# Top scores of eight attention heads on one core of Trainium2: twelve of the marking steps on GpSimd, the eighth head through TensorE, and V projected after the last pushes

**Profiler page.** How to read it: one execution, slowest core, us unless ns; L and a number is a source line. 1 busy time by engine, 2 the same in 40 slices (tenths; PEclk the granted TensorE clock), 3 DMA queues, 4 the chain that set the end, 5 groups by cost and what they waited for, 6 DMA issues and landing times.

```text
span 138.0 us, 1957 instructions; the slowest of 8 cores (135.9 to 138.0 us)
## 1 busy us (share of the span) xinstructions
PE 118.4 (86%) x621; PEld 66.6 (48%) x621; DVE 96.8 (70%) x257; ACT 81.5 (59%) x185; POOL 51.7 (37%) x94
## 2 busy tenths in 40 slices
PE   7999997969799997999986795999979979897730
PEld 2325783648363466643442242445645755665320
DVE  1503499999626417899899988889533399999551
ACT  3035989999266513998699932145520879891000
POOL 2576000679991060467868970000001000760010
PEclk9999999999985799999999779779999999999965
DMA  3999200000000000000000000000000000000000
GB/s 86 198 279 272 67 0 0 7 0 0 5 0 0 0 0 0 5 0 0 0 0 0 0 0 5 2 0 5 0 5 0 0 0 0 0 5 0 0 0 19
DMA packets 763, 3.31 MB, mean 24 GB/s; under 512 B 112, under 2 KB 176, under 8 KB 624
## 3 DMA queue, kind: packets, MB, share of 16 engines
q1 hardware_dynamic: 752, 3.18, 9.3%
HBM read 3.11 MB, written 0.07 MB: 23 GB/s over the span
## 4 chain that ended last, share of the span: by engine, by line
PE 44%; DVE 25%; ACT 13%; issue 12%; POOL 3%; DVEq 0%; POOLq 0%; ACTq 0%
PE psum L437 11%; DVE state_all L1058 10%; PE psum L633 5%; ACT prob L904 3%; PE psum L678 3%; PE psum L621 3%; PE psum L643 3%; DVE psum L1077 3%; ACT decay L843 2%; DVE read_all L1166 2%; PE psum L698 2%; PE psum L611 2%; ACT above L918 2%; DVE read_all L1063 2%; ACT L818 2%
## 5 line engine op out<-in xcount | busy, mean ns | idle before, releaser
L437 PE MATMUL psum<-zeros 128*128 128x512 bf16 x79 | 25.0, 461 | 0.0
L516 PE MATMUL psum<-read_all,table_mid 128*128 128x256 f32 x64 | 16.2, 391 | 2.2 <-DVE read_all L1063 1.7
L307 POOL TENSOR_TENSOR gn_rs<-gn_var,neg_half 64x1 f32<-64x1 f32 x4 | 2.2, 552 | 42.3 <-DVE gn_var L1025 42.3
L1132 DVE MAX8 top<-psum 128x8 f32<-128x256 f32 x44 | 15.9, 419 | 1.4 <-PE psum L643 1.2
L633 PE MATMUL psum<-zeros 128*128 128x512 bf16 x49 | 14.9, 403 | 0.0
L843 ACT ACTIVATE decay<-minus_dt,rate 128x255 f32<-128x255 f32 x32 | 13.8, 499 | 1.4 <-DVE minus_dt L1052 1.3
L516 PEld LDWEIGHTS psum<-read_all,table_mid 128*128 128x128 f32 x64 | 11.3, 189 | 5.7 <-DVE read_all L1063 3.2
L437 PEld LDWEIGHTS psum<-zeros 128*128 128x128 bf16 x79 | 8.0, 112 | 11.9 <-issue 7.8
L313 POOL TENSOR_TENSOR state_all<-dtu,b_copy 128x1024 f32<-128x1024 f32 x2 | 4.7, 2360 | 23.5 <-ACT b_copy L850 23.5
L918 ACT ACTIVATE above<-attn,neg_top 128x256 bf16<-128x256 f32 x30 | 13.3, 510 | 0.0
L1058 DVE TENSOR_TENSOR_SCAN state_all<-decay,state_all 128x512 f32<-128x512 f32 (+1 forms) x6 | 9.5, 1575 | 0.4 <-ACT decay L843 0.4
(11 more groups left out here) (261 smaller groups left out, 242.1 us busy)
## 6 DMA issues: line engine op xcount, KB each, us to landing
table_late<-in_late SPq DMA_DIRECT2D x1, 1200.0 KB, 12.5
table_mid<-in_mid SPq DMA_DIRECT2D x1, 749.5 KB, 7.0
table_early<-in_early SPq DMA_DIRECT2D x1, 401.0 KB, 3.3
rows<-in_rows SPq DMA_DIRECT2D x1, 352.0 KB, 12.9
rows<-in_rows SPq DMA_DIRECT2D x1, 208.0 KB, 12.8
table_first<-in_first SPq DMA_DIRECT2D x1, 128.5 KB, 2.7
out<-out_sb SPq DMA_DIRECT2D x1, 64.0 KB, 2.0
```

The source lines that it names most:

```text
L437: pe.matmul(bank(k, P, 512), zeros[:, 0:P], zeros[:], start=True, stop=True)
L516: ins = pe.matmul(bank(MAMBA_BANK["y"]), W["ident"], read[g][:, j, :], start=False, stop=(g == NCH - 1 and j == PER - 1))
L1132: dve.max(top[:, t, taken], source).then_inc(AT["best"], 1)
```

**Timings so far.**

| what | value |
|---|---|
| time, median of 3 | 139.97 us (139.83 to 140.11) |
| profiled execution, its own time | 139.81 us |
| its span on the slowest core (core 4) | 138.0 us |
| busy: TensorE, VectorE, ScalarE, GpSimd | 86%, 70%, 59%, 37% |
| MAX8 on PSUM, 128x256 (L1132) | 44, mean 419 ns |
| ScalarE relu, 128x256 (L918) | 30, mean 510 ns |
| GpSimd clip, 128x256 (L330) and subtract, 128x512 (L336) | 12, mean 473 ns; 6, mean 1042 ns |
| filler matmul, 128x512 bf16 (L633) | 49, mean 403 ns |
| VectorE, first MAX8 to last MAX8 | from 54.10 to 88.97 us |
| first transpose of the masked heads (L678) | 93.22 us |
| granted clock of TensorE, 53 to 75 us | 1.00 |

**Reference program.**

```python
x = x + L0(gn(x))     # layer norm, a small Mamba per 16 channels, a two-layer MLP with GELU, a 1x1 convolution, SiLU
x = x + L1(gn(x))     # attention with a learned top-k
x = x + L2(gn(x))     # Mamba over 64 channels
x = x + L3(gn(x))     # channel gates

# L1, 8 heads of 8 channels, n = 256 positions
q, k, v = split(conv3x3_depthwise(conv1x1(x)))
attn = q @ k.T * scale                              # 8 x 256 x 256
prob = softmax(attn)
entropy = -(prob * log(clip(prob, 1e-12))).sum(-1).mean(-1)
keep = ceil((sigmoid(mlp(entropy)) * 0.9 + 0.1) * n)   # one number for each head
kth  = sort_descending(attn)[..., keep - 1]
out  = softmax(where(attn >= kth, attn, -inf)) @ v
```

**Patch.**

- All eight heads are peeled (`PEELED = 8`): the MATCH_REPLACE8 of the eighth head are gone, and TensorE pushes 24 times (head and round) in place of 21.
- GpSimd computes 12 of the 24 marks in place of 6 of 21, in one pass, max and then subtract, straight to bf16, with three buffers in place of two. ScalarE has 12 in place of 15, in another order among its copies and exponentials.
- The filler matmuls of the pushes change from 22, 14 and 13 in the three rounds to 20, 8 and 8. V is projected after the last push, and `values` is waited for only ahead of the transposes.
- The weights that were folded together at the end of L0 (fc2 with the 1x1 convolution, the bias of fc1, the dt weights of L2) are computed elsewhere: the first two inside the scan, the last one in the attention's start. In L0's end stand 5 fillers in place of those matmuls and one filler, and 2 fillers between fc1 and L597. The kernel starts with 8 fillers in place of 7.

```diff
-PEELED = 7
-FILL = ((5, 5, 5, 5, 0, 1, 1), (2, 2, 2, 2, 2, 2, 2), (2, 2, 2, 2, 2, 2, 1))
+PEELED = 8
+FILL = ((5, 3, 2, 2, 2, 2, 2, 2), (1, 1, 1, 1, 1, 1, 1, 1), (1, 1, 1, 1, 1, 1, 1, 1))
-POOL_ABOVE = ((0, 2), (0, 5), (1, 1), (1, 3), (1, 5), (2, 1))
-V_AFTER = (3, 3, 4, 4, 5, 6)
+POOL_ABOVE = ((0, 2), (0, 3), (0, 5), (0, 6), (1, 0), (1, 2), (1, 3), (1, 5), (1, 7), (2, 0), (2, 2), (2, 4))
+POOL_RING = 3
...
             for i, t in enumerate(tiles_of(h)):
-                pool.tensor_scalar(clip[:, i, :], attn[:, t, :], HIGHEST, top[:, t, last:last + 1], ALU.min,
-                                   ALU.max).then_inc(AT["clip"], 1)
...
-            pool.tensor_tensor(above_pool[:, n % 2], clip[:], top[:, QT * h:QT * h + QT, last:last + 1].to_broadcast([P, QT, L]),
-                               ALU.subtract).then_inc(AT["above_pool"], 1)
+                pool.tensor_scalar(above_pool[:, n % POOL_RING, i, :], attn[:, t, :], top[:, t, last:last + 1],
+                                   top[:, t, last:last + 1], ALU.max, ALU.subtract).then_inc(AT["above_pool"], 1)
...
             pe.matmul(bank(1, 64), W["mean16"], sq[:], start=True, stop=True).then_inc(LN["b"]["var"], 1)
-            combine_mlp_pe(pe)
-            keep_warm(pe, 5, 1)
+            keep_warm(pe, 5, 5)
             pe.wait_ge(LN["b"]["norm"], 1)
             for k in range(2):
                 pe.matmul(bank(2 + k), W[("fc1a", "fc1b")[k]], norm[:], start=True, stop=True).then_inc(fc1_ps, 1)
-            pe.matmul(bank(0, P, P), W["l2_wx_dt"], W["l2_wdt"], start=True, stop=True).then_inc(combined_ps, 1)
-            pe.wait_ge(combined_sb, 2)
+            keep_warm(pe, 5, 2)
...
-            for _ in range(7):
+            for _ in range(8):
                 pe.matmul(bank(5, P, 512), ones[:, 0:P], ones, start=True, stop=True)
...
             for k in range(PEELED):
                 push_pe(pe, 0, k)
-                if k == V_AFTER[0]:
-                    pe.wait_ge(AT["scores"], HEADS)
-                for step in range(TAP_STEPS):
-                    if V_AFTER[step] == k:
-                        ins = project(pe, bank(V_BANK, 64), slice(P, 192), step)
-                        if step == TAP_STEPS - 1:
-                            ins.then_inc(AT["v_ps"], 1)
...
             for k in range(PEELED):
                 push_pe(pe, 2, k)
-            pe.wait_ge(AT["values"], 1)
-            for k in range(POOL_HEADS):
+            pe.wait_ge(AT["best"], best_count(3, 0))
+            for step in range(TAP_STEPS):
+                ins = project(pe, bank(V_BANK, 64), slice(P, 192), step)
+            ins.then_inc(AT["v_ps"], 1)
+            pe.wait_ge(AT["best"], best_count(3, 1))
+            for k in range(POOL_HEADS - 2):
                 entropy_pe(pe, k)
...
```

More of the change, by code:

```diff
@@ L121, in build @@
         wdt0 = sb("wdt0", [P, P])
-        combined = sb("combined", [P, 3 * 64 + P])
+        combined = sb("combined", [P, 3 * 64 + 2])
+        wdt2 = sb("wdt2", [P, P])[:]
         wout_c, fm = combined[:, 0:64], [combined[:, 64:128], combined[:, 128:192]]
-        wdt2 = combined[:, 192:192 + P]
+        fc1_b1 = combined[:, 192:194]
         fc1_bias = sb("fc1_bias", [P, 2])
@@ L167, in build @@
         above = sb("above", [P, RING, L], BF16)
-        above_pool = sb("above_pool", [P, 2, QT, L], BF16)
-        clip = sb("clip", [P, QT, L])
+        above_pool = sb("above_pool", [P, POOL_RING, QT, L], BF16)
         push = sb("push", [P, P], BF16)
@@ L225, in build @@
         AT = sems("at", ("pad", "shifted", "side", "qk_ps", "k", "q", "v_ps", "v", "vT_ps", "values", "scores_ps", "scores",
-                         "best", "neg", "above", "clip", "above_pool", "pushed", "exps", "logZ", "mlz", "floor", "clipped", "zeros", "ent_zero", "ent_rows", "weighted",
+                         "best", "neg", "above", "above_pool", "pushed", "exps", "logZ", "mlz", "floor", "clipped", "zeros", "ent_zero", "ent_rows", "weighted",
                          "ent_ps", "ent_sum", "ent_all", "gate_hid", "gate_ps", "gate_dve", "gate_act", "tie",
@@ L238, in build @@
         ORDER = [g * 4 + r for r in range(4) for g in range(2)]
-        QK_BANK, V_BANK, ENT_BANK = 6, 7, 7
+        QK_BANK = 6
         ENT_ALL, GATE, TIES = (slice(at, at + n) for at, n in ((400, HEADS), (416, HEADS), (432, 1)))
         SCORE_BANK = {h: k for k, h in enumerate(ORDER)}
-        WARM_BANK = SCORE_BANK[ORDER[0]]
-        FM_BANK, FC1_B_BANK = 6, 7
+        V_BANK, ENT_BANK, WARM_BANK = (SCORE_BANK[h] for h in ORDER[:3])
         TURN_BANK, PV_BANK, PROJ_BANK, SHARE_BANK = (0, 1, 2), 3, 5, 7
@@ L326, in above_on_pool @@
             pool.wait_ge(AT["best"], best_count(r, k))
-            if n > 0:
-                pool.wait_ge(AT["above_pool"], n)
-            for i, t in enumerate(tiles_of(h)):
-                pool.tensor_scalar(clip[:, i, :], attn[:, t, :], HIGHEST, top[:, t, last:last + 1], ALU.min,
-                                   ALU.max).then_inc(AT["clip"], 1)
[L332 to L335, removed]
-            pool.tensor_tensor(above_pool[:, n % 2], clip[:], top[:, QT * h:QT * h + QT, last:last + 1].to_broadcast([P, QT, L]),
-                               ALU.subtract).then_inc(AT["above_pool"], 1)
+            if n >= POOL_RING:
+                r2, k2 = POOL_ABOVE[n - POOL_RING]
+                pool.wait_ge(AT["pushed"], QT * (PEELED * r2 + k2 + 1))
+            if r == 0:
+                pool.wait_ge(AT["scores"], COPY_ORDER.index(k) + 1)
+            for i, t in enumerate(tiles_of(h)):
+                pool.tensor_scalar(above_pool[:, n % POOL_RING, i, :], attn[:, t, :], top[:, t, last:last + 1],
+                                   top[:, t, last:last + 1], ALU.max, ALU.subtract).then_inc(AT["above_pool"], 1)
         def entropy_pool(pool, k):
@@ L392, in _ @@
             pool.tensor_tensor(bn_shift[:], W["bn_b"], bn_t[:, 0:1], ALU.subtract).then_inc(const["bn"], 1)
+            pool.wait_ge(combined_sb, 1)
+            pool.tensor_tensor(fc1_bias[:], fc1_b1, W["b_fc1"], ALU.add).then_inc(const["fc1_bias"], 1)
             pool.wait_ge(loaded["late"], 16)
@@ L548, in mamba_scan_pe @@
             spread_group(pe, s, 1, 1, C_BANK[1])
+            if s == 0:
+                combine_out_pe(pe)
             sum_states(pe, s, 0, (2, 3), 1)
@@ L551, in mamba_scan_pe @@
             spread_group(pe, s, 1, 2, C_BANK[2])
+            if s == 0:
+                combine_mlp_pe(pe)
             pe.wait_ge(m["copied"], nth(s, "copied", 2))
@@ L554, in mamba_scan_pe @@
             if s == 0:
-                combine_pe(pe)
+                combine_bias_pe(pe)
             else:
@@ L564, in mamba_scan_pe, with combine_out_pe @@
             sum_states(pe, s, 3, (3,), 5)
-        def combine_pe(pe):
+        def combine_out_pe(pe):
             pe.matmul(psum[:, MAMBA_BANK["combined"], 0:64], W["woutT"], W["cent16"], start=True, stop=True).then_inc(combined_ps, 1)
@@ L572, in combine_mlp_pe, with combine_bias_pe, combine_dt_pe @@
             for k in range(2):
-                ins = pe.matmul(psum[:, FM_BANK, 64 * k:64 * k + 64], W[("fc2aT", "fc2bT")[k]], W["w_mix"], start=True, stop=True)
+                at = 64 + 64 * k
+                ins = pe.matmul(psum[:, MAMBA_BANK["combined"], at:at + 64], W[("fc2aT", "fc2bT")[k]], W["w_mix"], start=True, stop=True)
             ins.then_inc(combined_ps, 1)
+        def combine_bias_pe(pe):
             for k in range(2):
-                ins = pe.matmul(psum[:, FC1_B_BANK, k:k + 1], W[("fc1a", "fc1b")[k]], W["b_norm1"], start=True, stop=True)
+                at = 192 + k
+                ins = pe.matmul(psum[:, MAMBA_BANK["combined"], at:at + 1], W[("fc1a", "fc1b")[k]], W["b_norm1"], start=True, stop=True)
             ins.then_inc(combined_ps, 1)
+        def combine_dt_pe(pe):
+            pe.matmul(bank(0, P, P), W["l2_wx_dt"], W["l2_wdt"], start=True, stop=True).then_inc(combined_ps, 1)
         def tail_pe(pe):
@@ L637, in push_pe @@
                     m = POOL_ABOVE.index((r, k))
-                    pe.wait_ge(AT["above_pool"], m + 1)
-                    source = above_pool[:, m % 2, t, :]
+                    pe.wait_ge(AT["above_pool"], QT * m + t + 1)
+                    source = above_pool[:, m % POOL_RING, t, :]
                 else:
@@ L713, in _ @@
             group_pairs_pe(pe, 1)
+            combine_dt_pe(pe)
             keep_warm(pe, 5, 6)
@@ L723, in _ @@
             pe.wait_ge(AT["k"], 1)
+            pe.wait_ge(combined_sb, 2)
             for r in range(4):
@@ L728, in _ @@
                 push_pe(pe, 0, k)
-                if k == V_AFTER[0]:
-                    pe.wait_ge(AT["scores"], HEADS)
-                for step in range(TAP_STEPS):
-                    if V_AFTER[step] == k:
-                        ins = project(pe, bank(V_BANK, 64), slice(P, 192), step)
-                        if step == TAP_STEPS - 1:
-                            ins.then_inc(AT["v_ps"], 1)
             for k in range(PEELED):
```

(67 more changed lines are left out.)

**Forecast.** VectorE was taken to set the pace between the first and last MAX8. From 139.97 us, less 3.5 (search) and 1.1 (end of L0), plus 0.45 (eighth filler), came 135.8 us, range 134.1 to 138.1.

**Outcome.** The kernel now needs 7.1% more time.

After the change the kernel takes 150.20 us, the median of four runs (148.89 to 150.46), against 139.99 us before (139.83 to 140.11). The ratio is 1.0712, with a 95% interval of 1.0634 to 1.0791. The forecast was 135.8 us, in a range of 134.1 to 138.1 us.

What follows compares the result with a forecast made beforehand.

Steps and rivals of the forecast that it cites:

- The step that failed: GpSimd in the search: a mark costs two passes of 473 ns, about 0.95 us, so twelve take 11.4 us.
- The gain of the search: First to last MAX8: dropped MATCH_REPLACE8 and smaller gaps, less one new gap, together gain 3.5 us.
- 2.8 from the MATCH_REPLACE8 that go: VectorE in the search: three pairs of MATCH_REPLACE8 with drain, 0.94 us each, all on the path, 2.8 us.
- smaller gaps: VectorE's waits in the search for TensorE and ScalarE, expected to shrink by 1 us.
- a new gap: VectorE in the search: one new wait of 0.3 us, counted against the gain.
- the marks lead VectorE by several heads: In the search: marks run several heads ahead of VectorE, whose pace is about 0.7 us for a head.
- the prediction's way to a slower kernel: Search: fewer fillers, clock at 1.2 GHz, pushes 0.86 us a head, late V and entropy sums; 140.8 us, slower by over 0.2% 0.07.
- The end of L0: Ahead of fc1: five dense fillers may hold the clock and dt matmul leaves; 1.7 us or next to nothing, counted 1.1.
- The start: Kernel start: the eighth filler costs 0.45 us, since TensorE is on the chain there.

**Why the prediction was wrong.**

**The main cause.** GpSimd became the engine that sets the pace of the search. Its new one-pass mark took 1.22 us for a tile of 128x256, 24 of them back to back took 28.9 us, from 53.1 to 82.0 us, and VectorE's MAX8 stood idle 8.7 us for pushes that waited for them. With six of the twelve heads' marks given back to ScalarE, and all else left, two runs of the kernel took 138.4 and 140.5 in place of 150.2 us, and those waits fell to 0.1 us. So about ten microseconds, the whole loss, hang on the number of marks that GpSimd has. With a form of the mark that was 0.084 us shorter (subtract, then max with a constant), GpSimd's 24 marks took 2.1 us less and the kernel 2.1 us less; the median span of its cores fell by 1.05 us.

**The step that failed.** The prediction priced a mark at two passes of 473 ns, 11.4 us for twelve heads in a search of some 20 us. That price belonged to another instruction: the clip of the kernel before, min with a constant and then max with a per-row value. The new one, max and then subtract of a per-row value, takes 1218 ns, so a head costs 2.44 us and twelve cost 29. The old mark, two clips and one subtraction over both tiles, had cost 2 x 0.473 + 1.042 = 1.99 us for a head. The change thus made the mark dearer, not cheaper, and doubled the number. The trace of the kernel before had a warning in its smaller groups: GpSimd's multiplication of an identity of 128x128 by a per-row value took 615 ns, half as many columns as the clip and more time:

```profile
L379 POOL TENSOR_SCALAR diag_D<-table_mid 128x128 f32<-128x128 f32 x1 | 0.6, 615 | 0.0
```

An operation was priced by its name (tensor_scalar) and its shape, and not by its arithmetic steps. It is these that count, not the bf16 output: in six instructions added to the kernel after, min with a constant and max with a per-row value took 0.47 us to bf16, and max and subtract of a per-row value 1.22 us to float32.

**The gain of the search.** The prediction expected 3.5 us there: 2.8 from the MATCH_REPLACE8 that go, 1.0 from smaller gaps, less 0.3 for a new gap. That the marks lead VectorE by several heads, as it said, holds only while each engine that makes them is faster than VectorE on its share. With six marks on GpSimd the whole search took 33.3 us against 34.95 before (54.10 to 89.05), so 1.6 of the 3.5 us were won, with 3.4 us of waiting for ScalarE's last logarithm inside it. The MATCH_REPLACE8 are gone from the path, but more than half of what was expected was lost to the engine that took on the marks. And up to the gate's sum even that was lost: from the first MAX8 to it the slowest core took 37.5 us, against 34.9 before; a core of the same execution whose clock was 1.00 behind the pushes took 34.2 us.

**What was not thought of: the queue behind the marks.** GpSimd also has four heads' entropies, and it does them in order after its marks. In the kernel before they ended at 81.87 us, just ahead of VectorE's; in the kernel after they ran from 82.13 to 92.14 us. That cost twice. VectorE's eight entropy products, now beside GpSimd's, took 879 in place of 481 ns, 3.2 of the 3.7 us lost in that stretch. With six marks, where GpSimd was done with its entropies, they took 0.48 us again. The Trainium skill, page "SBUF — State Buffer", section "Who interferes with whom", says that a VectorE instruction with two inputs in SBUF contends with a GpSimd instruction that reads SBUF; the entropy product has two such inputs, and its 481 to 879 ns agree. The other part is that the gate could not come before the last entropy sum. VectorE waited for it, 1.4 us on the six cores with the full clock behind the search and 4.9 us on the slowest one, so 3.5 of these 4.9 us are the clock.

**The clock in the search, the prediction's way to a slower kernel.** It named fewer fillers and a fall to 1.2 GHz within the search, a head's pushes slower than VectorE, and V and the entropy sums at half speed at its end, for 140.8 us. The fall came, but most of the loss did not come from it. Within the search the clock was 0.50 from 62 to 82 us on one core and from 70 to 74 us on the slowest one, and GpSimd's 24 marks took 28.8 to 28.9 us without a gap on all eight, so TensorE's speed was not what held them up. Behind the search it cost time. In the kernel after, the granted clock was 0.50 from 92.3 to 99.3 us on the two slowest cores and 1.00 on the other six, which were up to 4.3 us shorter. It is also part of what kept the profiled execution with six marks at 140.5 us: there V's projection and the first entropy sums took 3.9 us on a core at full clock and 7.2 us on one at about half.

**The end of L0.** The prediction counted 1.1 us, as a mean of 1.7 if dense fillers hold the clock and nothing if they don't. They hold it: the clock was 1.00 where it had been 0.50, and the four passes of the product behind GELU took 1.08 in place of 1.90 us. With one filler in place of five they went back to 1.77 to 1.97 us on all eight cores. The mechanism was right and the size half of what it is: with the same seven fillers at the start, cores that were early there began the masking of q at 48.0 in place of 50.3 us, the late ones at 49.9 in place of 52.0, so 2.1 to 2.3 us were gained. Some 1.4 to 2.0 us of that are the fillers; the rest was not taken apart.

**The start.** The prediction counted 0.45 us against the eighth filler, since TensorE is on the chain there. The sign was wrong. The filler does add 0.42 us, but with it TensorE was at full speed in the next matmul on 41 of 48 cores, against 4 of 16 with seven fillers, and such a core reaches the masking of q some 2 us earlier (48.4 against 50.4 us). Since the slowest of eight cores counts, little of this shows in the time: the kernel with the shorter mark took 148.3 us with seven fillers and 148.1 with eight, while the median span of its cores was 145.6 and 143.95 us.

In sum, 3.8 us were gained ahead of the search and 14.7 us lost from its first MAX8 to the transposes, on the slowest core of each kernel. Part of the 3.8 is luck of the cores: the one before was late at the start, the one after was not.

**What stays open.** A kernel whose marks are both right and fast on GpSimd was not tried, so it isn't shown that the whole change would have come to 135.8 us with such a mark. The waits of the kernel with six marks say that it also needs TensorE's clock behind the pushes and room on ScalarE. V was not put back among the pushes by itself, so what its new place costs or gives, apart from the clock, isn't shown either.

**What to carry to other kernels.**

Price an instruction on GpSimd by a row with the same two operations, not by one of the same name and shape; if there is none, take the slowest row of that kind as the bound, and multiply by the number of instructions before asking whether the engine has room. When work is moved to an engine that was idle, look at what stands behind it in that engine's queue: here the entropies were pushed back ten microseconds, and the gate with them. Work that is put behind a stretch in which TensorE waits may run at half clock there, as V and the first entropy sums did here on one core (7.2 us) and not on another (3.9 us). A kernel that is timed by its slowest core pays when any one of its cores is so hit.

**What the runs showed of the hardware.**

- GpSimd's tensor_scalar on one tile of 128x256: min with a constant and max with a per-row value 0.47 us, to float32 or bf16; a single max or a single subtraction with a per-row value 0.92 us; subtract and max with a constant 1.14 us; the same with a second per-row operand 1.22 us. One operation costing twice as much as two was not expected. The Trainium skill, page "GPSIMD Engine Reference", section "4.1 Engine selection", calls instructions of one input roughly line-rate beside VectorE. Here the single max took 0.92 us for 256 columns, about twice a MAX8 of VectorE on as many (0.42 us), and only the pair of min and max came near that; the measurement decides.
- VectorE's entropy product, two inputs in SBUF, took 0.48 us alone, 0.67 to 0.69 us beside GpSimd's tensor_scalar and 1.47 to 1.48 us beside its tensor_tensor. GpSimd's min and max went from 0.47 to 0.63 us beside it.
- One filler matmul of 0.42 us more at the start changed how often TensorE was at full speed some 2 us later: on 41 of 48 cores with eight fillers, on 4 of 16 with seven. The cores of one execution, which run the same program on like data, differ in this.
